# Running routed experts only on the tokens that chose them, with the rows grouped by expert in DRAM

## What was changed

The routed experts leave the passages. The kernel now has three phases.

- For each group the engines do WKV, feed-forward, attention, the router and the shared expert. The router ranks the experts per token, counts with small matmuls how many earlier tokens chose each expert, and so gets for each of a token's three choices a row number in a DRAM buffer with one region per expert. GpSimd writes the token's normalised row (256 values and 16 of routing data) to those three places, with six indirect DMAs of 128 rows per group. The residual plus the shared expert's output goes to DRAM too.
- After the last group a table says for each of 54 tiles of 128 rows which expert it is of and where it starts. 27 steps take two tiles each: load the rows, transpose, multiply by W1 and Wg together (512 columns) and by W2, with the expert's number read into a register of TensorE that selects the weights, scale by the routing weight, and write the rows by two indirect DMAs to their place in a buffer of rank by token.
- Then the three ranks of each group are loaded, added to the stored sum, and the output is stored.

The rest is rewritten with it. Each engine follows one flat list of ticks (AT, 1,674 ticks) in place of the slots and loops. The shared expert, the scores, the product with the values, the output projection and the router's logits are single fp32 matmuls instead of three fp32r ones, and their operands are no longer split. WKV's two products by the values are both on GpSimd, the time ramp is added by a matmul with one row of weights, signs are made by ScalarE, raw weights land in the buffers of their low parts, and x, the values and x1 have two buffers each.

The diff is cut to the routed part, with two of the fp32 products.

```diff
--- before.py
+++ after.py
...
-            def expert_slot(g, slot):
-                for d in [d for d in range(NE) if slot == OUT_AT[d]]:
-                    expert_weights(g, d, 3)
-                    pe.wait_ge(s["ghi_ready"], NE * g + d + 1)
-                    if d == 0:
-                        pe.wait_ge(s["r_step"], ROUTER_STEPS * g + 1)
-                    else:
-                        pe.wait_ge(s["acc_done"], NE * g + d)
-                    tokens_by_weights(bank_out, gated_hi[:, d % 2], gated_lo[:, d % 2],
-                                      moe_hi[:, d, 2], moe_lo[:, d, 2],
-                                      (s["glo_ready"], NE * g + d + 1)).then_inc(s["out_done"], 1)
-                e, part = divmod(slot, 3)
-                if slot < 3 * NE and part == 0:
-                    expert_weights(g, e, 1)
...
+    REGION = TOKENS + P
+    TILES = (TOP_K * TOKENS + NR * (P - 1)) // P
+    NP = TILES // 2
+    DUMMY = NR * REGION
...
+    rows_d = nc.dram_tensor("rows_d", (DUMMY + P, ROW), F32, kind="Internal").ap()
+    ranks_d = nc.dram_tensor("ranks_d", (TOP_K * TOKENS, D), F32, kind="Internal").ap()
+    acc_d = nc.dram_tensor("acc_d", (NG, P, G * D), F32, kind="Internal").ap()
...
+        @block.sync
...
+                for _ in due("fill", tick):
+                    sp.wait_ge(s["b_step"], table_step("b_fill"))
+                    for e in range(NR):
+                        at = sp.value_load(fill_at[0:1, e:e + 1], min_val=0, max_val=DUMMY - P)
+                        sp.dma_start(rows_d[bass.ds(at, P), :], fill[:]).then_inc(s["filled"], 16)
+                for i in due("ld_tiles", tick):
+                    if i == 0:
+                        sp.wait_ge(s["b_step"], table_step("b_row"))
+                        sp.wait_ge(s["dummy_filled"], 16)
+                        sp.wait_ge(s["filled"], 16 * NR)
+                        for k in range(2):
+                            sp.wait_ge(s[f"scattered{k}"], 16 * PER_GROUP * (NG // 2))
+                    if i >= NB:
+                        sp.wait_ge(s["xtr"], i - NB + 1)
+                        sp.wait_ge(s["pick_done"], i - NB + 1)
+                    for t in range(2):
+                        at = sp.value_load(row_at[0:1, 2 * i + t:2 * i + t + 1], min_val=0, max_val=DUMMY)
+                        sp.dma_start(tile_rows[i % NB][:, t], rows_d[bass.ds(at, P), :]).then_inc(s[f"rows_in{i % NB}"], 16)
+                for g in due("ld_acc", tick):
+                    sp.wait_ge(s["acc_stored"], 16 * NG)
+                    sp.dma_start(acc_in[g], acc_d[g]).then_inc(s["acc_back"], 16)
+                for g in due("ld_ranks", tick):
+                    if g == 0:
+                        for k in range(NB):
+                            sp.wait_ge(s[f"y_sent{k}"], 32 * len(range(k, NP, NB)))
+                        sp.wait_ge(s["y_done"], NP)
+                    if g >= 4:
+                        sp.wait_ge(s["add2"], g - 3)
+                    sp.dma_start(ranks_in[g % 4].rearrange("p (r d) -> p r d", d=D), ranks_g[:, g]).then_inc(s[f"ranks_back{g % 4}"], 16)
+                for g in due("st_out", tick):
+                    sp.wait_ge(s["add2"], g + 1)
+                    sp.dma_start(out_g[:, group(g), :], acc_in[g].rearrange("p (b d) -> p b d", b=G)).then_inc(s["stored"], 16)
...
+        @block.tensor
...
+                for f in due("score", tick):
+                    for ready in ("qc", "kc"):
+                        pe.wait_ge(s[ready], f + 1)
+                    wait(pe, "xt_ready", f)
+                    pe.wait_ge(s["ld_keys"], 16 * C * (f + 1))
+                    accumulate([(bank_s[:, b * 2 * T:(b + 1) * 2 * T], query[:, c, b * P:(b + 1) * P], keys[:, :, c, b])
+                                for b in range(G) for c in range(C)], 0, 1).then_inc(s["score"], 1)
...
+                for f in due("h1", tick):
+                    pe.wait_ge(s["xt_ready"], f + 1)
+                    if f == 0:
+                        pe.wait_ge(s["ld_sh"], 48)
+                    wait(pe, "acc_done", f)
+                    accumulate(weights_by_tokens(bank_h[0], ws1, xt), 0, 1).then_inc(s["h1_done"], 1)
+                for f in due("h2", tick):
...
+                for f in due("shared", tick):
+                    pe.wait_ge(s["gated_done"], f + 1)
+                    accumulate(tokens_by_weights(bank_h[0], act_buf, ws2), 0, 1).then_inc(s["shared_done"], 1)
...
+                for i in due("xtr", tick):
+                    pe.wait_ge(s[f"rows_in{i % NB}"], 32 * (i // NB + 1))
+                    if i == 0:
+                        pe.wait_ge(s["b_step"], table_step("b_count"))
+                        pe.wait_ge(s["b_step"], table_step("b_fill"))
+                    wait(pe, "tile_lo", i)
+                    for t in range(2):
+                        for c in range(C):
+                            last = nc.tensor.transpose(bank_xt[:, (t * C + c) * P:(t * C + c + 1) * P],
+                                                       tile_rows[i % NB][:, t, c * P:(c + 1) * P], ident[:])
+                    last.then_inc(s["xtr"], 1)
...
+                for i in due("h", tick):
+                    pe.wait_ge(s["tile_hi"], i + 1)
+                    if i == 0:
+                        pe.wait_ge(s["b_step"], table_step("b_expert2"))
+                        pe.wait_ge(s["moe_lo_done"], len(moe_pieces))
+                        pe.wait_ge(s["relu_done"], PAIRS * NG)
+                        pe.wait_ge(s["qc"], NG)
+                    if i == 1:
+                        pe.wait_ge(s["acc_done"], NG)
+                        pe.wait_ge(s["gated_done"], NG)
+                    wait(pe, "g_done", i - 1)
+                    for t in range(2):
+                        e = pe.value_load(expert_of[0:1, 2 * i + t:2 * i + t + 1], min_val=0, max_val=NR - 1)
+                        dst = bank_tile[i % 2][:, t]
+                        for n, (m, w) in enumerate(((tile_h, w13_hi), (tile_h, w13_lo), (tile_l, w13_hi))):
+                            if n == 2 and t == 0:
+                                pe.wait_ge(s["tile_lo"], i + 1)
+                            last = accumulate([(dst, flat(m[i % 2][:])[:, (t * C + c) * P:(t * C + c + 1) * P],
+                                                w[:, bass.ds(e, 1), c]) for c in range(C)], n, 3)
+                    last.then_inc(s["h_done"], 1)
...
+                for i in due("gtr", tick):
+                    pe.wait_ge(s["g_done"], i + 1)
+                    if i == 0:
+                        pe.wait_ge(s["kc"], NG)
+                    wait(pe, "g_lo_done", i)
+                    for t in range(2):
+                        for c in range(C):
+                            last = nc.tensor.transpose(bank_gt[:, (t * C + c) * P:(t * C + c + 1) * P],
+                                                       gate_buf[i % 2][:, t, c * P:(c + 1) * P], ident[:])
+                    last.then_inc(s["gtr"], 1)
...
+                for i in due("y", tick):
+                    pe.wait_ge(s["g_hi_done"], i + 1)
+                    if i == 0:
+                        pe.wait_ge(s["xt_ready"], NG)
+                    if i == 1:
+                        pe.wait_ge(s["x3_ready"], NG)
+                    wait(pe, "y_out", i - 1)
+                    for t in range(2):
+                        e = pe.value_load(expert_of[0:1, 2 * i + t:2 * i + t + 1], min_val=0, max_val=NR - 1)
+                        dst = bank_y[i % 2][:, t * D:(t + 1) * D]
+                        for n, (m, w) in enumerate(((g_hi, w2_hi), (g_hi, w2_lo), (g_lo, w2_hi))):
+                            if n == 2 and t == 0:
+                                pe.wait_ge(s["g_lo_done"], i + 1)
+                            last = accumulate([(dst, m[i % 2][:, (t * C + c) * P:(t * C + c + 1) * P],
+                                                w[:, bass.ds(e, 1), c]) for c in range(C)], n, 3)
+                    last.then_inc(s["y_done"], 1)
...
+        @block.gpsimd
...
+                for n in due("scatter", tick):
+                    f, i = divmod(n, PER_GROUP)
+                    b, j = divmod(i, TOP_K)
+                    if i == 0:
+                        pool.wait_ge(s["r_step"], router_step(f, "spot_ready"))
+                        pool.wait_ge(s["norm3"], f + 1)
+                        pool.wait_ge(s["r_step"], router_step(f, "weighted"))
+                        pool.wait_ge(s["r_step"], router_step(f, "aimed"))
+                    nc.gpsimd.indirect_dma_start(rows_d, bass.IndirectOffsetOnAxis(ap=spot_id[f % 2][:, b, j:j + 1], axis=0),
+                                                 xrow[f % 2][:, b], None, bounds_check=DUMMY - 1,
+                                                 oob_is_err=False).then_inc(s[f"scattered{f % 2}"], 16)
+                for n in due("y_send", tick):
+                    i, t = divmod(n, 2)
+                    if t == 0:
+                        pool.wait_ge(s["y_out"], i + 1)
```

(168 more changed lines are left out.)

1665 lines of the change are left out of this document (838 added, 827 removed), and 61 rows, old and new, of the table AT.

## The program it belongs to

```python
x = x + tanh(g_xattn[0]) * wkv(w, u, layernorm(x), ctx)
x = x + tanh(g_ffn[0]) * (relu(layernorm(x) @ sign(up).T * up_scale) @ sign(down).T * down_scale * output_scale)
x = x + tanh(g_xattn[1]) * attention(layernorm(x), ctx, wq, wk, wv, wo)
x = x + tanh(g_ffn[1]) * moe(layernorm(x))

def moe(x):
    def expert(x, w1, wg, w2):
        return silu(x @ w1) * (x @ wg) @ w2
    output = expert(x, Ws1, Wsg, Ws2)
    probas = softmax(x @ gate_w + gate_b)
    _, idx = top_k(probas + biases, 3)
    top = take_along_axis(probas, idx)
    top = top / sum(top)
    for e in range(7):
        w_e = sum(top * (idx == e))          # zero for the experts that a token did not choose
        output = output + expert(x, W1[e], Wg[e], W2[e]) * w_e
    return output
```

## Baseline

| what | value |
|---|---|
| time, median of 3 runs (lowest to highest) | 519.68 us (518.98 to 519.99) |
| the profiled execution's own time | 519.55 us |
| span of its profile | 517.7 us |
| TensorE matmuls, busy | 453.4 us (88% of the span), 3680 instructions |
| VectorE busy | 358.9 us (69%) |
| GpSimd busy | 262.4 us (51%) |
| ScalarE busy | 242.3 us (47%) |
| moved by DMA | 20.53 MB, mean 40 GB/s |

### One profiled run, no edit

How to read it: one execution, slowest core, us unless ns; L and a number is a source line. 1 busy time by engine, 2 the same in 40 slices (tenths; PEclk the granted TensorE clock), 3 DMA queues, 4 the chain that set the end, 5 groups by cost and what they waited for, 6 DMA issues and landing times.

```text
span 517.7 us, 10208 instructions
## 1 busy us (share of the span) xinstructions
PE 453.4 (88%) x3680; PEld 441.8 (85%) x3680; DVE 358.9 (69%) x790; ACT 242.3 (47%) x496; POOL 262.4 (51%) x321
## 2 busy tenths in 40 slices
PE   0056463999999999999999999999999999999996
PEld 0045352999999999999999999999999999999896
DVE  4773662499748977697769965997489765666654
ACT  2247554634464445734563456344654445343231
POOL 2469797555455624582457435553456234513132
PEclk9997696799999999999999999999999999999999
DMA  5435254001100110011000200011001000000000
GB/s 162 144 102 163 82 170 134 1 1 43 42 21 1 42 42 22 0 41 41 0 20 14 63 5 20 0 41 41 20 0 41 0 21 2 1 2 19 2 1 20
DMA packets 26760, 20.53 MB, mean 40 GB/s; under 512 B 2928, under 2 KB 26736, under 8 KB 26736
## 3 DMA queue, kind: packets, MB, share of 16 engines
q1 hardware_dynamic: 26736, 20.21, 13.3%
HBM read 18.11 MB, written 2.10 MB: 39 GB/s over the span
## 4 chain that ended last, share of the span: by engine, by line
PE 49%; POOL 21%; issue 19%; DVE 5%; ACT 3%; DMA 1%; SPq 1%; POOLq 0%; DVEq 0%; ACTq 0%
PE h L406 20%; PE side L406 15%; PE expert_out L406 11%; POOL gated_lo L798 5%; POOL moe_lo L852 4%; PE side L397 3%; POOL hid_lo L803 2%; POOL p_state L814 2%; POOL rstd_f L788 2%; POOL kl L841 1%; ACT xfn L638 1%; POOL rstd_f L790 1%; DMA gates_raw<-in_output_scale 1%; POOL rstd_w L788 1%; DVE q_state L1033 1%
## 5 line engine op out<-in xcount | busy, mean ns | idle before, releaser
L798 POOL TENSOR_TENSOR gated_lo<-work,gated_hi 128x512 fp32r<-128x512 f32 x64 | 82.8, 1294 | 97.6 <-ACT gated_hi L623 97.6
L406 PE MATMUL h<-xmh,moe_hi 128*128 128x256 f32 x512 | 84.7, 288 | 2.7 <-ACT cmp L627 2.0
L406 PE MATMUL h<-xmh,moe_lo 128*128 128x256 f32 x512 | 82.1, 282 | 0.0
L406 PE MATMUL h<-xml,moe_hi 128*128 128x256 f32 x512 | 82.0, 282 | 0.0
L406 PEld LDWEIGHTS h<-xmh,moe_hi 128*128 128x128 f32 x512 | 70.2, 191 | 4.4 <-issue 4.2
L406 PEld LDWEIGHTS h<-xml,moe_hi 128*128 128x128 f32 x512 | 70.3, 191 | 0.0
L406 PEld LDWEIGHTS h<-xmh,moe_lo 128*128 128x128 f32 x512 | 70.2, 190 | 0.0
L803 POOL TENSOR_TENSOR hid_lo<-hid,hid_hi 128x512 fp32r<-128x512 f32 x32 | 41.5, 1297 | 55.5 <-ACT hid_hi L633 55.3
L992 DVE SCALAR_TENSOR_TENSOR work<-expert_out,wgt,work 128x256 f32<-128x256 f32 x112 | 48.9, 478 | 15.6 <-PE expert_out L406 13.8
L997 DVE SCALAR_TENSOR_TENSOR work<-work,h 128x512 f32<-128x512 f32 x64 | 43.4, 678 | 14.0 <-ACT work L617 14.0
L617 ACT ACTIVATE work<-h 128x512 f32<-128x512 f32 x64 | 38.0, 594 | 31.4 <-PE h L406 31.3
(11 more groups left out here) (191 smaller groups left out, 917.0 us busy)
## 6 DMA issues: line engine op xcount, KB each, us to landing
xw<-in_x SPq DMA_DIRECT2D x8, 256.0 KB, 2.9
vT<-in_ctxT_in SPq DMA_DIRECT2D x16, 128.0 KB, 2.4
ctxT_a<-in_ctxT_in SPq DMA_DIRECT2D x16, 128.0 KB, 2.4
ctx_a<-in_ctx_in SPq DMA_DIRECT2D x8, 256.0 KB, 3.0
more_raw<-in_W SPq DMA_DIRECT2D x8, 256.0 KB, 2.9
out<-work SPq DMA_DIRECT2D x8, 256.0 KB, 2.2
work<-in_W SPq DMA_DIRECT2D x6, 256.0 KB, 3.1
more_raw<-in_Wg SPq DMA_DIRECT2D x4, 256.0 KB, 2.8
```

Source lines behind the costliest of these rows:

```text
L406: last = nc.tensor.matmul(dst, a, b, start=(part == 0 and i == 0), stop=(part == parts - 1 and i == len(steps) - 1), skip_group_check=True)
L798: nc.gpsimd.tensor_tensor(flat(gated_lo[:, e % 2]), act_buf[:, e % 2], flat(f32(gated_hi[:, e % 2])), ALU.subtract).then_inc(s["glo_ready" ...
```

## Measured

Change in run time: +11.2%.

The changed kernel takes 577.72 us (median of 4, 574.67 to 580.4) against 519.59 us: a ratio of 1.112, 95% interval 1.105 to 1.119. It is 58 us slower, outside the range and on the other side of the forecast.

What follows compares the result with a forecast made beforehand. TensorE was taken to bound the kernel where the change acts; first phase 270, table and first loads 15, tile work 141, register reads 15 and tail 30 gave 471 us, predicted as 470, 8 chances in 10 between 420 and 525 us.

Steps and rivals of the forecast that it cites:

- the forecast had 250 us (520 - 270): First phase, up to the table: forecast at about 270 us, against about 520 us for the whole kernel before.
- the 201 us forecast for them: Everything after the first phase: table and first loads 15, tile work 141, register reads 15, tail 30 us.
- Seven eighths of the experts' TensorE time, 239 us, leave the passages: Old passages: experts take about 273 of TensorE's 453 us; the routed seven eighths, 239 us, would leave.
- The first phase keeps the other 214 us of TensorE and the 56 us of idle time, 270 us: Layers before the table: 214 us of TensorE work remain, 56 us idle ahead of the first experts stays, about 270 us.
- That GpSimd would be close behind: First phase: GpSimd, with more WKV work and the scatters added, would be close behind the about 270 us.
- The tile work is 141 us and everything else fits under TensorE: Tile steps: matmuls 115 us, transposes at most 26 us; VectorE and ScalarE fit under TensorE's 5.2 us per pair.
- Register reads 15 us: Tile steps: 108 register reads on TensorE's own queue, with nothing to hide them, put at 15 us.
- the rival built on them: Tile steps: reads stall about 1 us each, steps chain, 8.5 us a pair, about 545 us; slower given 0.14.
- Table and first row loads 15 us, tail 30 us: Unhidden pieces around the tile steps: table and first loads 15 us; rank rows coming back 37 us, 30 counted.
- the 170 used as a bound: Tail: 6.3 MB of rank rows load at about 170 GB/s, the trace's fastest, 37 us; loads may run faster.

## Looking back

### Why the prediction was wrong

**The main cause.** Taking the routed experts out of the passages freed far less time than TensorE spent on them, and running them afterwards, with nothing beside them, cost more than was freed. In the kernel before, with all seven routed experts removed and nothing put in their place, the time fell from 519.8 to only 476.1 us. With the first phase of the changed kernel in place of these passages, and nothing behind it, it fell to 371.5 us, so 148 us in all, where the forecast had 250 us (520 - 270). The table, the tile steps and the rank sums then added 206 us (577.7 - 371.5), close to the 201 us forecast for them. 206 - 148 is the 58 us that were lost. Of the 148 us, 44 came with the removal of the experts. The other 105 came with the rewrite of the layers, which left TensorE's busy time about as it was (280.3 us, then 277.5) and cut its idle time from 194 to 92 us. No run kept the routed experts inside the new order, so whether they would have filled waits there as well stays open.

**"Seven eighths of the experts' TensorE time, 239 us, leave the passages" was right as a count and wrong as a time.** The step that failed is that TensorE's busy time in a passage was taken for what set its length. It was busy 54.6 of 55 us, but without the routed experts the passage was still 53 us long with TensorE busy 34.5, held up by 10 us of waiting for one normalisation, and with its clock at 0.78. An engine that is 99% busy can be close to a second limit that its own work hides. The profile of the kernel before could have hinted at it: its chain that ended last (the work and the waits followed back from the last instruction) put only 49% of the span on TensorE.

```profile
PE 49%; POOL 21%; issue 19%; DVE 5%; ACT 3%; DMA 1%; SPq 1%; POOLq 0%; DVEq 0%; ACTq 0%
```

**"The first phase keeps the other 214 us of TensorE and the 56 us of idle time, 270 us" was the largest error in the sum.** Up to the table it took 352 us: 270 us of busy TensorE, 56 more than forecast, and 82 us of idle time, 26 more. The idle time of the first 115 us stayed as forecast (53 us); the forecast had none behind it, and there were 29 us. Part of the busy time is new work. In a group, six fp32 products at 1.81 us each (eight instructions of 0.226 us, or sixteen of half the columns) replace three-part ones of twelve matmuls at 0.119 us, 1.43 us, which adds 2.3 us. The ramp (the time ramp that matmuls with one row of weights now add) takes 2.1 us and the router's counts 0.7 us, so 5 us a group or 40 us in all, none of which was in the sum. Another part is the clock, which was at half for about 6 us of the 37 us group that was looked at.

Yet the group's length did not follow TensorE's work. With the six products cut to one pass, 8 us less work a group, the kernel took 578.7 us, no less than the 577.7 of the changed kernel. Without the ramp it took 559.1 us, and with both cuts 562.6 us. With one-pass products the clock sank from 0.91 to 0.72 and TensorE's waits for GpSimd grew from 1.5 to 16.2 us of a stretch of 148 us. Without the ramp the clock of four groups rose from 0.91 to 0.99 and a group took 33.1 us instead of 36.9, more than the ramp's own 2.1 us. And with 32 idle matmuls a group added to the one-pass products, three groups took 33.9 us each at a clock of 0.82, against 37.0 us at 0.72 without them, though the start of the phase had lost 8 us and the kernel took the same 578.5 us. These figures point to the clock as a part of the length. How much of it the engines' fixed orders would hold at a full clock, no run shows, so the cause inside the first phase stays open between the two.

That GpSimd would be close behind was said; how it would act was not. In its queue four scatters of 0.97 us, with pauses of 0.30 us between them, stand in front of a subtraction that the feed-forward block needs. In the changed kernel TensorE waited for such subtractions for only 1.5 us of 148. Without the scatters the first phase alone took 354.2 us against 371.5, one run each, and in a trace of 363.1 us a group was only 0.8 us shorter (35.8 against 36.6). So the scatters cost something, but that they set the length of the first phase is not shown. The Trainium skill, "GPSIMD Engine Reference", Key points, says that indirect DMAs are only to be had from GpSimd; by that, the scatters could not simply move to a freer queue. No run here tried another queue.

The Trainium skill, "TensorE: Matmul & The Clock Gate", HAM oscillation, says that waits between bursts of matmuls let the clock fall, so that the next burst starts slow. The changed kernel's trace agrees where TensorE had been idle (busy 2.75 of 6 us, then 0.50 for 3 us). The falls behind the single-row matmuls, with TensorE busy all the time, are not of that kind.

**"The tile work is 141 us and everything else fits under TensorE" held in kind.** The 27 steps took 172 us with TensorE busy for 153.8 us. They followed each other every 5.85 us (from the first gate activation at 379.8 us to the last at 531.8), almost the 5.8 us that tile work and register reads (141 + 15) gave together. Most of the 16 us by which these two were too low lie before the first such activation and behind the last.

**"Register reads 15 us" was too high, and the rival built on them did not happen.** The pauses called issue ahead of matmuls in the tile stretch come to 6 us, none longer than 0.3 us. The rival's 545 us was nearer than the forecast but still too low, and its reason (a chain in the tile steps at 8.5 us each) was not what happened: the time was lost in the first phase.

**"Table and first row loads 15 us, tail 30 us" were 7 us too low and 3 us too high.** They took 22 and 27 us. The tail's loads ran at up to 315 GB/s, faster than the 170 used as a bound.

### What to carry to other kernels

Before work is taken off the engine that is 99% busy, find out what the rest would take without it: remove the work, put nothing in its place, and time that. Here it gave back 44 us, not 239. This is the price of the work in that order and not a bound on the gain, since a rewrite of the layers brought it to 148 us; but it says how much of the gain has to come from the rewrite. Work that fills the waits of a chain is cheap where it is (44 us for 239 us of TensorE's time), and costs its full time once it gets a phase of its own (172 us with TensorE busy for 154). Moving about half of the experts' rows there (54 tiles of 128, of 7 times 2,048) cost more, 206 us, than all of them had cost in the old passages. That such a phase should run beside the layers rather than behind them, and that slow entries such as indirect DMAs should not stand in an in-order queue ahead of something that others wait for, follows from this but was not tried.

### What the runs showed of the hardware

- The granted clock fell from 2.4 to 1.2 GHz while TensorE was busy without a gap, right behind eight fp32 instructions with one row of operands, mixed with transposes: in three of four groups, at 170, 208 and 245 us. With those instructions left out none of these falls was there, and the mean clock of the four groups was 0.99 instead of 0.91.
- With 8 us less TensorE work in a group (one-pass products) the mean clock was 0.72 instead of 0.91, TensorE was busy for 122 instead of 134 of 148 us, and the kernel's time was unchanged.
- An fp32 product of 256 columns is two instructions of 0.226 us each, four times the 0.113 us of an fp32r matmul in the same stretch.
- An indirect DMA of 128 rows holds GpSimd for 0.97 us and comes with a pause of 0.30 us between two; reading a register that chooses the weights went with pauses of TensorE of at most 0.3 us.
